# A one-core audio tower on Trainium2: shorter lags between the stages of attention, and its end written out as a list

## The chip, the cores and the metric

The kernel runs on one core of a Trainium2 chip. A core has TensorE (PE in the rows; PEld is its weight load), VectorE (DVE), ScalarE (ACT), GpSimd (POOL) and SyncE (SP, which here only issues DMAs). Each engine works through its own list of instructions in order, and semaphores join the lists. The metric is the device time of one execution in microseconds (us).

## The reference

The input is 64 clips of 375 frames of 128 features. Patches of 16 frames with a stride of 8 give 46 tokens a clip, 2944 in all. One layer of attention and one of experts follow, each added to its input:

```python
tokens = jnp.einsum('bnpd,edp->bne', patches, Wr) + b
h = tokens
h = h + attention(layernorm(h))     # 8 heads of 16, softmax over the clip's 46 tokens
h = h + experts(layernorm(h))
# experts: softmax over 64 router logits, the 42 largest kept and softmaxed again -> comb
#          h = gelu(x @ w1[e] + b1[e]);  y = h @ w2[e] + b2[e];  out = sum over e of comb[:, e] * y
```

All 64 experts are computed for every token and weighted by `comb`, which is 0 for the 22 that fall out. Arithmetic is float32. The large products are made of three products of high and low halves (`x_hi`, `x_lo` and so on).

## The kernel before

**Tiling.** Two clips are a pair (92 tokens), two pairs a quad (184 tokens, 16 quads), four pairs a group (368 tokens, 8 groups). Features lie on partitions, tokens on columns. `xin` holds one group of raw frames.

**Token stage.** Each of 16 turns `t` embeds half a group. A turn has positions 0 to 4; positions 0 to 3 each hold a `unit` (L517): four transposes of frames of the next group (L472), and six matmuls (L488 to L490). At L633 (TensorE), L832 (ScalarE), L1031 (VectorE) and L426 (GpSimd) the same double loop puts other work between units by its lag behind the turn.

**Attention of quad i**, at turn i + lag: `project_in` (L527, queries, keys and values) and `heads`, `values` on ScalarE at lag 3; `mask` (L389) on GpSimd; `scores` (L548) at lag 4, then `shift` (maximum and subtraction, VectorE L955), `exponents` (ScalarE), `total` (VectorE), `weights_of` (GpSimd L399); `flip` (transposes, L565), `flipped` (ScalarE), `weigh` (L575), `mixed` and `project_out` (L590) at lag 5; `residual` (VectorE L973) at lag 6.

**Normalisation of group g** is `centre` (L494), `square` (ScalarE), `variance`, `plus_eps` (VectorE), `invert` (GpSimd L356), `spread` (L507) and `normal` (VectorE L940). There is one before attention and one before the experts. Both use PSUM bank 4. After the second, `high_part` and `low_part` make the halves of `x`, and `logits` (L612) feeds the routing: on VectorE `route(g, 0)` to `route(g, 3)` (L1004, three rounds of eight largest), `probabilities` and `gates` on ScalarE, `gate_weights` on GpSimd, and `combine(g)` (TensorE L623 and ScalarE L799), which writes 368 columns of `combT`. The table in `second_norm` (L227) gives turn and position of each step; the last three groups have rows of their own. Seven turns (16 to 22) follow the 16 with tokens in them.

**Experts.** `up` (L670) fills a block of up to 512 tokens, GELU runs on ScalarE (L869), VectorE multiplies by `comb` (`mul`, L1058) and makes the low half (`low`, L1069), `down` (L682) adds to six PSUM banks, which start with `b2` times `comb` (L719). `comb` goes through DRAM: SyncE writes a third of it (L309) when its groups are in `combT`, waits, and broadcasts its rows (L312). Before the loop come 12 blocks of `up` for expert 0; `down` starts after them. On VectorE the order there is `mul` of third 0, `mul` 1, `low` 0, `mul` 2, `low` 1 and so on.

**Loads.** SyncE issues all: `W_raw`, four pairs of frames (3 DMAs each, L275 to L278) after GpSimd's zeroing of all of `xin` (L329), eight small tensors, the first two experts' weights, then the frames of group 1 on, each pair when `xin` has been read.

Of the kernel before, what the change touches and what calls it, by code (L numbers as in the profile page):

```python
# [11 lines left out]
P = 128  # L12
# [7 lines left out]
def audio_tower(nc, x, tok_W, tok_b, w_qkv, w_out, b_out, w1, b1, w2, b2, router_w, router_b, out):  # L20
# [9 lines left out]
    GP = 4  # L30
# [22 lines left out]
    with ExitStack() as ctx:  # L53
# [16 lines left out]
        parity_mask = sb("parity_mask", [PN, 2, HD])  # L70
# [32 lines left out]
        g_lo = parts_lo[:, 0:2 * TOK].rearrange("p (s n) -> p s n", s=2)  # L103
        WT_AT = GROUPS // 2 * GN
# [20 lines left out]
        sq, diag, xg = (gflat[:, free_at + k * GN:free_at + (k + 1) * GN] for k in range(3))  # L125
        assert free_at + 3 * GN <= 2 * TOK

        at = [0]
# [17 lines left out]
        PT_PS = [ps[:, j, :].rearrange("p (c n) -> p c n", c=4) for j in range(2)]  # L146
# [5 lines left out]
        LN_BANK, TOKEN_BANK = 4, 5  # L152
# [16 lines left out]
        s_const = sem("s_const")  # L169
        s_bias = sem("s_bias")  # L170
# [41 lines left out]
        EMBED_TURNS = 2 * GROUPS  # L212
        TURNS = EMBED_TURNS + 7

# [4 lines left out]
        def embedded(t):  # L219

            return (t // 2, t % 2 * 4) if t < EMBED_TURNS else None

        def first_norm(t):

            return t // 2 - 1 if t % 2 == 0 and 0 <= t // 2 - 1 < GROUPS else None

        def second_norm(g, what):  # L227

            late = {"centre": (18, 0), "square": (18, 1), "variance": (18, 2), "eps": (18, 2), "invert": (18, 2),
                    "spread": (18, 4), "scaled": (18, 4), "x_hi": (18, 4), "x_lo": (18, 4), "logits": (19, 0),  # L230
                    "q0": (19, 2), "exp": (19, 2), "q1": (19, 3), "q2": (19, 4), "gates": (19, 4), "q3": (20, 1), "cw": (20, 1)}
            if g == GROUPS - 3:
                return late[what]
            late = {"centre": (19, 2), "square": (19, 3), "variance": (19, 3), "eps": (19, 4), "invert": (19, 4),
                    "spread": (20, 0), "scaled": (20, 0), "x_hi": (20, 1), "x_lo": (20, 1), "logits": (20, 1),
                    "q0": (20, 2), "exp": (20, 3), "q1": (20, 4), "q2": (21, 1), "gates": (21, 1), "q3": (21, 2), "cw": (21, 2)}
            if g == GROUPS - 2:
                return late[what]
            late = {"centre": (21, 0), "square": (21, 0), "variance": (21, 1), "eps": (21, 1), "invert": (21, 1),
                    "spread": (21, 3), "scaled": (21, 3), "x_hi": (21, 3), "x_lo": (21, 3), "logits": (21, 4),  # L240
                    "q0": (21, 4), "exp": (21, 4), "q1": (22, 0), "q2": (22, 1), "gates": (22, 1), "q3": (22, 2), "cw": (22, 2)}
            if g == GROUPS - 1:
                return late[what]
            at, pos = {"centre": (8, 4), "square": (9, 0), "variance": (9, 0), "eps": (9, 0), "invert": (9, 0),
                       "spread": (9, 2), "scaled": (9, 2), "x_hi": (9, 3), "x_lo": (9, 4), "logits": (9, 3),
                       "q0": (9, 3), "exp": (9, 4), "q1": (10, 0), "q2": (10, 2), "gates": (10, 3), "q3": (11, 1), "cw": (11, 4)}[what]
            return 2 * g + at, pos

        def due(t, pos, what):

            return [g for g in range(GROUPS) if second_norm(g, what) == (t, pos)]

        COMBINED = {16: (0, 1), 17: (2,), 18: (3,), 20: (4,), 21: (5,)}
        COMB_BANK = (6, 7, 5, 6, 5, 6, 5, 2)
        LAST_COMBINED = (0, 1)

        block = ctx.enter_context(nc.Block())
# [7 lines left out]
        def _(sp):  # L265
# [14 lines left out]
            for p in range(GP):  # L280
                frames(0, p)
# [845 lines left out]
```

## Time and profile before

| | us |
|---|---|
| median of three runs (1330.38 to 1333.28) | 1331.72 |
| the profiled execution | 1330.83 |
| its span | 1329.1 |
| outside the span | 1.7 |
| TensorE busy in the span | 1272.7 (96%) |
| VectorE | 1108.8 (83%) |
| ScalarE | 949.9 (71%) |
| GpSimd | 331.4 (25%) |
| mean of one `mul`, one `high`, one `low` | 1.33, 1.02, 1.24 |
| broadcast of a third of `comb` (448 KB), issue to landing | 4.5 |

The page cuts the span in 40 slices of 33.2 us and gives the busy share in tenths, with the clock granted to TensorE:

```profile
PE   5999998669999999999999999999999999999998
DVE  3456765548999999999999999999999999999997
ACT  2455543347878888787878887878788887888786
PEclk8999997659999999999999999999999999999999
```

The first slice is the start, slices 2 to 6 are the token turns, 7 to 9 the end of attention and the entry into the experts. From slice 10 on the experts run evenly. A share is an average: what a change in a stage is worth is read from that stage.

### The profile page before, as it was taken

How to read it: one execution, taken by the hardware profiler on the slowest of the kernel's cores; microseconds unless marked ns; L12 is line 12 of the kernel's file. 1: busy time of each engine (PE TensorE's matmuls, PEld its weight loads, DVE VectorE, ACT ScalarE, POOL GpSimd, SP SyncE). 2: the span in 40 equal slices, each digit the busy share in tenths (PEclk: the TensorE clock that was granted, in tenths of full speed). 3: DMA queues.
4: the chain of work that ended last, by engine and by line, in shares of the span. 5: the costliest groups of instructions: out<-in, count | busy, mean ns of one | idle time of the engine just before them, and what ended most of it. 6: DMA issues, size and time to landing. Idle time of an engine off the chain costs nothing.

```text
span 1329.1 us, 21737 instructions
## 1 busy us (share of the span) xinstructions
PE 1272.7 (96%) x6828; PEld 1050.7 (79%) x6828; DVE 1108.8 (83%) x1349; ACT 949.9 (71%) x1437; POOL 331.4 (25%) x296
## 2 busy tenths in 40 slices
PE   5999998669999999999999999999999999999998
PEld 4888875447888888888888888888888888888886
DVE  3456765548999999999999999999999999999997
ACT  2455543347878888787878887878788887888786
POOL 3234433311222222222222222222222222222220
PEclk8999997659999999999999999999999999999999
DMA  5322100043333333333333333333233333333321
GB/s 171 98 71 66 29 1 1 1 122 104 111 107 107 107 107 107 107 107 111 118 116 123 116 107 107 107 107 107 107 107 107 112 121 117 122 114 107 107 99 46
DMA packets 44850, 129.69 MB, mean 98 GB/s; under 512 B 4818, under 2 KB 32786, under 8 KB 36754
## 3 DMA queue, kind: packets, MB, share of 16 engines
q1 hardware_dynamic: 44818, 129.26, 29.7%
q8 instruction: 21, 0.34, 0.1%
q14 instruction: 11, 0.09, 0.0%
HBM read 126.98 MB, written 2.26 MB: 97 GB/s over the span
## 4 chain that ended last, share of the span: by engine, by line
PE 92%; DVE 3%; ACT 2%; SPq 1%; issue 1%; POOL 1%; DMA 0%; DVEq 0%; ACTq 0%; POOLq 0%
PE ps L689 13%; PE ps L679 13%; PE ps L678 13%; PE ps L680 13%; PE ps L691 13%; PE ps L690 13%; PE ps L488 2%; PE ps L472 1%; PE ps L489 1%; PE ps L490 1%; PE ps L544 1%; PE ps L561 1%; PE ps L496 1%; PE ps L572 1%; PE ps L510 1%
## 5 line engine op out<-in xcount | busy, mean ns | idle before, releaser
L869 ACT ACTIVATE gbuf<-ps,b_col 128x512 f32<-128x512 f32 (+1 forms) x768 | 511.8, 666 | 200.6 <-PE ps L680 200.3
L1066 DVE TENSOR_TENSOR gbuf<-gbuf,cbuf 128x1024 f32<-128x1024 f32 (+1 forms) x384 | 511.5, 1332 | 73.2 <-ACT gbuf L869 62.6
L1073 DVE TENSOR_TENSOR parts_lo<-gbuf,parts_hi 128x1024 fp32r<-128x1024 f32 (+1 forms) x384 | 475.1, 1237 | 6.1 <-ACT parts_hi L878 6.1
L878 ACT ACTIVATE parts_hi<-gbuf 128x1024 fp32r<-128x1024 f32 (+1 forms) x384 | 390.3, 1017 | 4.0 <-DVE gbuf L1066 4.0
L689 PE MATMUL ps<-parts_lo,w_hi 128*128 128x512 f32 (+1 forms) x768 | 299.6, 390 | 0.7 <-DVE parts_lo L1073 0.7
L679 PE MATMUL ps<-x_hi,w_lo 128*128 128x512 f32 (+1 forms) x768 | 295.0, 384 | 0.0
L680 PE MATMUL ps<-x_hi,w_hi 128*128 128x512 f32 (+1 forms) x768 | 294.5, 383 | 0.0
L678 PE MATMUL ps<-x_lo,w_hi 128*128 128x512 f32 (+1 forms) x768 | 294.0, 383 | 0.1
L691 PE MATMUL ps<-parts_hi,w_hi 128*128 128x512 f32 (+1 forms) x768 | 293.5, 382 | 0.0
L690 PE MATMUL ps<-parts_hi,w_lo 128*128 128x512 f32 (+1 forms) x768 | 293.0, 382 | 0.0
L379 POOL TENSOR_TENSOR pool_tick<-eps_cols 128x1 f32<-128x1 f32 x62 | 12.0, 193 | 768.1 <-PE ps L691 768.1
L689 PEld LDWEIGHTS ps<-parts_lo,w_hi 128*128 128x128 f32 x768 | 144.1, 188 | 46.3 <-DVE parts_lo L1073 22.0
L678 PEld LDWEIGHTS ps<-x_lo,w_hi 128*128 128x128 f32 x768 | 144.9, 189 | 28.3 <-ACT gbuf L869 2.6
L679 PEld LDWEIGHTS ps<-x_hi,w_lo 128*128 128x128 f32 x768 | 144.8, 188 | 26.1
L680 PEld LDWEIGHTS ps<-x_hi,w_hi 128*128 128x128 f32 x768 | 144.7, 188 | 25.7
L691 PEld LDWEIGHTS ps<-parts_hi,w_hi 128*128 128x128 f32 x768 | 144.1, 188 | 25.2
L690 PEld LDWEIGHTS ps<-parts_hi,w_lo 128*128 128x128 f32 x768 | 144.2, 188 | 24.1
L382 POOL TENSOR_TENSOR w_lo<-w_raw,w_hi 128x512 fp32r<-128x512 f32 x64 | 136.0, 2124 | 5.1
L380 POOL CAST w_hi<-w_raw 128x512 fp32r<-128x512 f32 x64 | 92.7, 1449 | 10.1 <-DMA w_raw<-in_L_ffn_w 10.1
L931 DVE TENSOR_TENSOR parts_lo<-ps,parts_hi 128x376 fp32r<-128x376 f32 x64 | 34.2, 540 | 59.2 <-ACT parts_hi L752 58.9
L752 ACT ACTIVATE parts_hi<-ps 128x376 fp32r<-128x376 f32 x64 | 30.6, 487 | 27.7 <-PE ps L472 27.2
L796 ACT ACTIVATE cbuf<-ps 128x512 f32<-128x512 f32 x32 | 17.4, 596 | 37.8 <-PE ps L572 37.8
(125 smaller groups left out, 885.6 us busy)
## 6 DMA issues: line engine op xcount, KB each, us to landing
cbuf<-comb_scratch SPq DMA_DIRECT2D x62, 1472.0 KB, 6.4
w_raw<-in_L_ffn_w SPq DMA_DIRECT2D x128, 128.0 KB, 5.9
gbuf<-in_x SPq DMA_DIRECT2D x32, 256.0 KB
gbuf<-in_x SPq DMA_DIRECT2D x32, 112.0 KB
cbuf<-comb_scratch SPq DMA_DIRECT2D x4, 512.0 KB, 4.7
out_y<-cbuf SPq DMA_DIRECT2D x5, 256.0 KB, 2.8
W_raw<-in_L_tok_W SPq DMA_DIRECT2D x1, 1024.0 KB, 4.9
cbuf<-comb_scratch SPq DMA_DIRECT2D x2, 448.0 KB, 4.5
```

The lines of the kernel that those rows point to most:

```text
L380: pool.tensor_copy(w_hi[:, slot, :], w_raw[:, slot, :]).then_inc(w_hi_done, 1)
L382: pool.tensor_tensor(w_lo[:, slot, :], w_raw[:, slot, :], w_hi[:, slot, :].bitcast(F32), ALU.subtract).then_inc(w_split, 1)
L678: pe.matmul(o, w_hi[:, slot, cols], x_lo[:, s:s + n], start=True, stop=False)
L679: pe.matmul(o, w_lo[:, slot, cols], x_hi[:, s:s + n], start=False, stop=False)
L680: pe.matmul(o, w_hi[:, slot, cols], x_hi[:, s:s + n], start=False, stop=True).then_inc(up_done, 1)
L689: pe.matmul(o, w_hi[:, slot, cols], g_lo[:, gs, s:s + n], start=False, stop=False, skip_group_check=True)
L690: pe.matmul(o, w_lo[:, slot, cols], g_hi[:, gs, s:s + n], start=False, stop=False, skip_group_check=True)
L691: mm = pe.matmul(o, w_hi[:, slot, cols], g_hi[:, gs, s:s + n], start=False, stop=last, skip_group_check=True)
L869: act.activation(gbuf[:, gs, s:s + m], ps[:, 6 + t % 2, 0:m], ACT.Gelu, bias=b1_col[:, b, :]).then_inc(gelu_done, 1)
L878: act.activation(g_hi[:, gs, s:s + n], gbuf[:, gs, s:s + n], ACT.Copy).then_inc(hi_done, 1)
L1066: dve.tensor_tensor(gbuf[:, gs, s:s + n], gbuf[:, gs, s:s + n], cbuf[:, cs, s:s + n], ALU.mult).then_inc(mul_done, 1)
L1073: dve.tensor_tensor(g_lo[:, gs, s:s + n], gbuf[:, gs, s:s + n], g_hi[:, gs, s:s + n].bitcast(F32), ALU.subtract).then_inc(lo_done, 1)
```

## The change

The head, the order of the token turns and everything up to the experts' loop change; the loop itself and the output do not.

- **Head.** VectorE zeroes only the padding of `xin`; GpSimd makes `ident` first and TensorE waits for that alone. Pairs 1 and 3 of group 0 are issued from ScalarE's queue. The frames of group 1 stand ahead of the first experts' weights. `parity_mask` is gone.
- **Lags.** `scores`, `shift` and `exponents` go to lag 3, `flip`, `weigh`, `project_out` and `residual` to lag 4. The second normalisation of group g and its routing come two turns earlier (`centre` in turn 2g + 6 in place of 2g + 8), and groups 0 to 4 are all in the formula. `combine` of groups 0 to 2 stands in the token turns; `b1` is transposed in turn 1.
- **End of attention.** In place of seven turns each engine has a list. The last three groups have their second normalisation in `xn`, and groups 5 and 7 in PSUM bank 5; the last three quads' `flip` writes banks 6 and 7.
- **Routing.** On VectorE `route(5, 1)` to `route(7, 3)` stand behind the normalisation of group 7 with nothing between; on ScalarE `gates(5)`, then `probabilities` and `gates` of 6 and 7 stand ahead of the first GELU; the second expert's weights are split by GpSimd between `gate_weights` of 6 and 7. `combine(6)` and `combine(7)` follow the sixth and the twelfth `up`.

```diff
-            for p in range(GP):
-                frames(0, p)
+            for p in range(0, GP, 2):
+                frames(sp, 0, p)
...
+            for p in range(GP):
+                sp.wait_ge(s_xt, 2 * p + 2)
+                frames(sp, 1, p)
             for e in range(2):
                 weights(e, e)
...
-            pool.memset(gflat[:, 0:GP * STRIDE * D], 0.0).then_inc(s_xzero, 1)
+            dve.memset(xin[64:96, :, (T - N * STRIDE) * D:], 0.0).then_inc(s_xzero, 1)
...
+        NORM_AT = {"centre": (6, 4), "square": (7, 0), "variance": (7, 0), "eps": (7, 0), "invert": (7, 0),
+                   "spread": (7, 2), "scaled": (7, 2), "x_hi": (7, 3), "x_lo": (7, 4), "logits": (7, 3),
...
-                        if quad(t, 4) is not None:
-                            scores(t - 4)
+                    if pos == 2 and quad(t, 3) is not None:
+                        scores(t - 3)
...
+            project_in(QUADS - 3)
+            first_centre(Z)
+            second_centre(Z - 2)
+            variance(Z, ln, LN_BANK, sq)
+            flip(QUADS - 4)
+            second_variance(Z - 2)
+            scores(QUADS - 3)
+            weigh(QUADS - 4)
+            spread(Z, ln, LN_BANK, diag)
+            project_out(QUADS - 4)
+            second_spread(Z - 2)
+            project_in(QUADS - 2)
+            logits(Z - 2)
+            flip(QUADS - 3)
+            project_in(QUADS - 1)
+            scores(QUADS - 2)
+            weigh(QUADS - 3)
+            project_out(QUADS - 3)
+            combine(Z - 4)
+            second_centre(Z - 1)
+            flip(QUADS - 2)
+            scores(QUADS - 1)
+            weigh(QUADS - 2)
+            second_variance(Z - 1)
+            project_out(QUADS - 2)
+            combine(Z - 3)
+            second_spread(Z - 1)
+            logits(Z - 1)
+            flip(QUADS - 1)
+            weigh(QUADS - 1)
+            project_out(QUADS - 1)
+            second_centre(Z)
+            second_variance(Z)
+            second_spread(Z)
+            logits(Z)
+            combine(Z - 2)
...
+            second_normal(Z)
+            for q in range(1, 4):
+                route(Z - 2, q)
+            for g in (Z - 1, Z):
+                for q in range(4):
+                    route(g, q)
...
+            gate_weights(Z - 1)
+            pool.wait_ge(s_tok, GROUPS)
+            split(1, 1, 0)
+            gate_weights(Z)
...
+            gates(Z - 2)
+            combine(Z - 2)
+            for g in (Z - 1, Z):
+                probabilities(g)
+                gates(g)
```

SyncE's queue in the head, before. The last two small tensors (`b_raw`, `b_sb`), the experts' weights (`w_raw`), then the first frames of group 1 (`gbuf<-in_x`, in the loop):

```order
L288 DMA b_raw<-in_L_ffn_b 128x128
L288 DMA b_sb<-in_L_ffn_b 64x128
L290 DMA w_raw<-in_L_ffn_w 128x256
L291 DMA w_raw<-in_L_ffn_w 128x2x128
L290 DMA w_raw<-in_L_ffn_w 128x256
L291 DMA w_raw<-in_L_ffn_w 128x2x128
L296 UNCONDITIONAL_BRANCH
L296 ISA
L275 ISA
L275 DMA gbuf<-in_x 64x1x1024
L276 ISA
L276 DMA gbuf<-in_x 28x1x1024
```

And now:

```order
L284 DMA b_raw<-in_L_ffn_b 128x128
L284 DMA b_sb<-in_L_ffn_b 64x128
L265 DMA gbuf<-in_x 64x1x1024
L266 DMA gbuf<-in_x 28x1x1024
L268 DMA gbuf<-in_x 2x896
L265 DMA gbuf<-in_x 64x1x1024
L266 DMA gbuf<-in_x 28x1x1024
L268 DMA gbuf<-in_x 2x896
L265 DMA gbuf<-in_x 64x1x1024
L266 DMA gbuf<-in_x 28x1x1024
L268 DMA gbuf<-in_x 2x896
L265 DMA gbuf<-in_x 64x1x1024
```

The four weight loads have moved behind the frames of group 1, which now follow the small tensors at once.

ScalarE's queue from the last high half (`x_hi`) to the first GELUs, before. L806 and L808 are `probabilities` of group 7, L823 its `gates`, L801 `combine`, L869 GELU:

```order
L815 ACTIVATE x_hi<-gbuf 128x368
L806 ACTIVATE rflat<-rflat 128x192
L808 ACTIVATE rflat<-rflat 128x3x64
L801 ACTIVATE combT_sb<-ps 64x368
L823 ACTIVATE rflat<-rflat 128x64 x3
L801 ACTIVATE combT_sb<-ps 64x368
L869 ACT_TABLE_LOAD
L869 ACTIVATE gbuf<-ps,b_col 128x512 x2
L801 ACTIVATE combT_sb<-ps 64x368
L869 ACTIVATE gbuf<-ps,b_col 128x512 x3
L869 ACTIVATE gbuf<-ps,b_col 128x384
```

And now, where L880 and L882 are `probabilities`, L897 `gates`, L875 `combine`, L986 GELU:

```order
L889 ACTIVATE x_hi<-xn 128x368
L897 ACTIVATE rflat<-rflat 128x64 x3
L875 ACTIVATE combT_sb<-ps 64x368
L880 ACTIVATE rflat<-rflat 128x192
L882 ACTIVATE rflat<-rflat 128x3x64
L897 ACTIVATE rflat<-rflat 128x64 x3
L880 ACTIVATE rflat<-rflat 128x192
L882 ACTIVATE rflat<-rflat 128x3x64
L897 ACTIVATE rflat<-rflat 128x64 x3
L986 ACT_TABLE_LOAD
L986 ACTIVATE gbuf<-ps,b_col 128x512 x5
L986 ACTIVATE gbuf<-ps,b_col 128x384
```

Between the last high half and the first GELU stood one group's probabilities and gates; now three gates and two probabilities stand there.

## Rows read from the trace of the kernel before

**Rows 1.** Windows by stage (each engine: busy us, instructions; then granted clock).

```profile
0.00:22.85 22.85, 6.62 (x48) 6.04 (x49) 6.77 (x13) 6.90 (x13) 10.33 (x28) 0.86 0.59 173
22.85:26.70 3.85, 3.85 (x17) 3.77 (x18) 0.55 (x1) 0.91 (x2) 0.00 (x0) 0.51 0.59 183
26.70:199.54 172.84, 168.25 (x1670) 144.67 (x1670) 98.93 (x260) 82.71 (x189) 59.96 (x54) 0.98 0.21 57
199.54:278.79 79.25, 54.02 (x436) 36.42 (x435) 41.54 (x195) 27.65 (x66) 25.55 (x27) 0.65 0.06 17
278.79:308.69 29.90, 25.42 (x83) 16.30 (x84) 16.07 (x52) 17.58 (x27) 2.51 (x2) 0.76 0.33 92
```

**Rows 2.** Timeline of the start: SyncE's load issues, and TensorE.

```profile
18.59 0.59 SPq L275 DMA_DIRECT2D gbuf<-in_x  x1
...
22.85 0.86 PE L472 MATMUL ps<-ident,gbuf 94*128 94x94 f32 x4 [7.63 <-DMA gbuf<-in_x]
```

**Rows 3.** Timeline, last token turn: the wait for the second normalisation.

```profile
195.50 0.59 PE L616 MATMUL ps<-rb_sb,ones_row 1*128 1x192 f32 x2 [1.36 <-DVE gbuf L942]
```

**Rows 4.** Timeline, one routing step on VectorE beside GpSimd.

```profile
122.84 1.42 POOL L394 TENSOR_TENSOR cbuf<-cbuf,quarter_mask 128x736 f32<-128x736 f32 x1 [3.07 <-ACT cbuf L774]
123.01 1.28 DVE L1015 TENSOR_SCALAR rflat<-rflat 128x3 f32<-128x3 f32 x1
```

**Rows 5.** Chain of waits at the end of attention (start us, us, what).

```profile
228.25 1.43 PE ps L561 x16
229.68 0.91 PE ps L538 x2
...
231.20 1.18 PE ps L544 x16
...
242.28 0.94 DVE cbuf L959
...
249.49 1.56 PE ps L496 x2
...
252.80 1.09 ACT cbuf L796 x2
...
255.31 1.39 PE ps L503 x8
...
257.91 0.98 PE ps L593 x2
...
258.90 1.61 PE ps L510 x2
...
261.13 1.00 PE ps L616 x2
...
263.61 1.72 PE ps L572 x8
...
274.62 1.01 POOL inv L359
```

**Rows 6.** Timeline after the last normalisation.

```profile
278.25 0.54 DVE L942 TENSOR_TENSOR gbuf<-gbuf,ps 128x368 f32<-128x368 f32 x1 [0.26 <-PE ps L510]
...
281.36 0.36 DVE L1008 TENSOR_REDUCE rflat<-ps 128x3 f32<-128x192 f32 x1 [2.57 <-PE ps L619]
...
284.87 1.28 ACT L869 ACT_TABLE_LOAD   x1
...
287.81 0.18 DVE L1027 RECIPROCAL rflat<-rflat 128x3 f32<-128x3 f32 x1
...
290.17 0.78 PE L678 MATMUL ps<-x_lo,w_hi 128*128 128x512 f32 x1
...
290.55 0.47 ACT L801 ACTIVATE combT_sb<-ps 64x368 f32<-64x368 f32 x1 [2.98 <-PE ps L629]
...
293.79 0.83 SPq L312 DMA_DIRECT2D cbuf<-comb_scratch  x2
...
299.50 5.20 PE L719 MATMUL ps<-combT_sb,b_sb 64*128 64x512 f32 x12
```

More of the change, by code:

```diff
@@ L219, in embedded @@
         def embedded(t):
-            return (t // 2, t % 2 * 4) if t < EMBED_TURNS else None
+            return t // 2, t % 2 * 4
         def first_norm(t):
[L225 to L247, printed above, removed]
@@ L645, in _ @@
-                    if pos == 1 and first_norm(t) is not None:
-                        variance(first_norm(t), ln)
-                    if pos == 3 and first_norm(t) is not None:
-                        spread(first_norm(t), ln)
-                    for g in due(t, pos, "variance"):
-                        variance(g, l2)
-                    for g in due(t, pos, "spread"):
-                        spread(g, l2)
+                    if pos == 0 and quad(t, 3) is not None:
+                        project_in(t - 3)
@@ new lines, in _ @@
+                    if pos == 0 and first_norm(t) is not None:
+                        first_centre(first_norm(t))
+                    for g in due(t, pos, "variance"):
+                        second_variance(g)
+                    if pos == 1 and quad(t, 4) is not None:
+                        flip(t - 4)
+                    if pos == 1 and first_norm(t) is not None:
+                        variance(first_norm(t), ln, LN_BANK, sq)
+                    for g in due(t, pos, "spread"):
+                        second_spread(g)
@@ L653, in _ @@
+                    if pos == 2 and quad(t, 4) is not None:
+                        weigh(t - 4)
+                    if pos == 2 and quad(t, 3) is not None:
+                        scores(t - 3)
+                    if pos == 3 and first_norm(t) is not None:
+                        spread(first_norm(t), ln, LN_BANK, diag)
+                    if pos == 3 and quad(t, 4) is not None:
+                        project_out(t - 4)
                     for g in due(t, pos, "logits"):
                         logits(g)
+                    for g in due(t, pos, "combine"):
+                        combine(g, t - 2)
@@ L743, in _ @@
         def _(act):
+            act.wait_ge(s_xzero, 1)
+            for p in range(1, GP, 2):
+                frames(act, 0, p)
             for c in range(4):
@@ L859, in _ @@
[L859 removed]
+                    if pos < 4 and embedded(t)[0] + 1 < GROUPS:
                         frames_hi(embedded(t)[0] + 1, embedded(t)[1] + pos)
```

405 lines of the change are left out of this document (245 added, 160 removed).

## The prediction

> **What bounds the kernel now.** I read the page first (busy shares, the 40 slices), then the windows by stage, then the timeline and the chain of waits inside the stages that the change touches. The page says that TensorE is busy for 96% of the span, but the slices show where it is not: in the first, and in slices 7 to 9. The windows put numbers on that [rows 1]. Up to 22.85 us TensorE has 6.6 us of work. From 26.70 to 199.54, the token turns, it is busy for 168.3 of 172.8 us at a granted clock of 0.98, so TensorE's own work sets the pace. From 199.54 to 278.79, the end of attention, it is busy for 54.0 of 79.3 us, at a clock of 0.65: waits between engines set the pace there, and half of TensorE's speed is away as well (the levels are 1.2 and 2.4 GHz). From 278.79, the end of the last normalisation, to 308.69, where `down` of expert 0 is finished and the even loop begins, are 29.9 us. What follows is untouched, so the change in time is the change in where that point falls. I call the end of the token turns E (199.5), the end of the last normalisation R (278.8), and the entry into the loop L (308.7).
>
> **The head.** TensorE's wait of 7.63 us at 22.85 is for the frames of group 1 [rows 2]. Their first DMA was issued at 18.59, behind 12 frame loads, eight small tensors and four weight loads, so 4.3 us pass from that issue to the first transpose. In the new order SyncE has 6 frame loads and the 8 small ones ahead of it: 14 of 24 DMAs that took from 4.3 to 18.6 us in all, some 8.3 us, and they start about 3 us earlier since SyncE no longer waits for the large zeroing. That would be at about 9.6. The first pair of group 0 must also have been transposed, which I put at 10.5. So the first transpose of group 1 comes at about 15, and the low halves of group 0 on VectorE are done at the same time. That saves 7.8 us. In the first 3.85 us after the wait the clock was 0.51 [rows 1]; with hardly any idle time ahead this may stay at the high level, worth up to 1.9 us. I take 8.7. The bounds: 3, if the frames land no sooner because everything shares the DMA engines (busy for 0.59 of the head already) [rows 1], and 10.
>
> The profile shows the DMA engines at 0.59 in this stretch, neither idle nor full [rows 1]. The Trainium skill (DMA: Bandwidth & Descriptors, "Issuing engines are not separate DMA queues") says that DMAs started by different engines run on the same 16 engines and interleave, and that a second issuing engine saves only sequencer time. By that rule ScalarE's two pairs bring little and only the reordering counts; by the opposite view two queues would double the rate. My sum needs neither, and the low bound above stands for the rule.
>
> **Work moved into the token turns.** The shorter lags put one more quad's `scores`, `flip`, `weigh` and `project_out`, one more second normalisation with `logits`, and three `combine`s ahead of E. In the chain the durations are, at the low clock: scores 1.43, flip 1.72, weigh 0.8 (part of the 2.6 from 255.31 to 257.91), project_out 0.98, centre 1.56, variance 1.39, spread 1.61, logits 2.48 (261.13 to 263.61) [rows 5]; for a `combine` I take 0.85, as long as a weigh. The sum is 14.5, and at the high clock half of it, 7.3 us. All of it is on the path, since TensorE sets the pace there. Waits: 4.5 us in the turns before (172.8 less 168.3), of which the wait for the second normalisation is one, with 1.36 us [rows 3]. Now the inversion of group g + 1 (GpSimd) stands behind `weights_of` and `mask`, and its input behind `route(g, 3)`, in odd turns 9 to 15. I estimate 1 us of wait in each, in place of the old waits: no net change to +3. The chain exponents, total, weights, flip now has to fit from position 3 of one turn to position 1 of the next, about 5.5 us from the end of `scores` against 8.7 us of TensorE's own work in between, so it is covered; if the cover goes, see the second rival. E comes at 199.5 - 8.7 + 7.3 + 0.4 = 198.5.
>
> **The end of attention.** Each engine's list is walked with the durations of the chain [rows 5], at the low clock. Steps of VectorE and ScalarE without a row there are estimates from its 0.94 for half a shift and 1.09 for two copies: exponents 0.8, total 1.2, squares 0.9, residual 0.5, mixed 0.3. First part: up to `scores` of quad 14 TensorE has 3 project_in (each from 229.68 to 232.38, 2.7), 2 centres, 2 variances, 2 flips, 1 scores, 1 weigh, 2 spreads, 1 project_out, 1 logits: 8.1 + 3.1 + 2.8 + 3.4 + 1.4 + 0.8 + 3.2 + 1.0 + 2.5 = 26.3, and 1.4 for the scores themselves, 27.7. VectorE runs beside it and is a little earlier. Second part, to the end of `scores` of quad 15: shift 1.9 (two steps of 0.94), exponents 0.8, total 1.2, weights 1.4 (as the GpSimd step of rows 4), flip 1.7, scores 1.4, and 1.2 for the centre of group 6 in front of the flip: 9.6. Third, to `residual` of quad 15: shift and exponents 2.7, flipped 1.1, square 1.0, variance 1.4, project_out 1.0 and residual 0.5, total of eps and invert 2.1 (invert begins at 274.62; from there to the spread 1.9), spread 1.6, normal 0.5, logits 2.5, flip 1.7, flipped 1.1, weigh 0.8, mixed 0.3, project_out 1.0, residual 0.5: 19.8. Last, the normalisation of group 7: centre 1.6, squares 0.9, variance 1.4, eps and invert 2.1, spread 1.6, normal 0.5: 8.1. In all 65.2 us with the clock low throughout. With the clock high throughout TensorE's pieces halve, and the other engines' steps then hold it up, above all `total(13)` behind `route(4, 3)` on VectorE; the same walk gives 48. The old stretch had 0.65 [rows 1], which is 30% of the time at the high level; the new list is denser at first. I take 60, near the upper end: R at 258.5. The old stretch took 79.3, so 19 us go here; two turns' worth of waits disappear, and the routing of groups 5 to 7 with them.
>
> **What comes back after it.** That routing is only moved. Before, R to the first GELU was 286.15 - 278.79 = 7.4 us (the GELU follows the table load at once) [rows 6]: logits, one subtraction, probabilities, gates. Now VectorE has, from R, steps 1 to 3 of group 5: a whole route is 281.36 to 287.99, 6.6 us [rows 6], less 1.2 for step 0 and probabilities, 5.4. Then ScalarE does `combine(5)` ahead of `probabilities(6)`, +0.9. Route 6: 6.6. Step 0 of group 7, its probabilities, and up to its inverse: 2.0. Gates 1.1, table load 1.3. Sum 17.3. In rows 4 a VectorE step on three elements takes 1.28 us, more than twice a step on 368 columns (0.54) [rows 6]. It began at 123.01, and it ended when GpSimd's step of 1.42 us did, at 124.3. `split(1)` now falls into route 7, so I add 0.7: first GELU at R + 18.0, 10.6 later than before, while TensorE stands still with two blocks done.
>
> The Trainium skill (SBUF — State Buffer, "Who interferes with whom") states that the port pair of VectorE and GpSimd is an exclusive lock, so that the second to start blocks fully; rows 4 agree. By it the 0.7 would be up to 1.9 us, by free sharing none.
>
> From there: the third block of `up` starts 0.75 later; from it to the last block took 9.33 (290.17 to 299.50) [rows 6]; `combine(6)` in between 0.5: R + 28.6. Only then comes `combine(7)`, which before stood ahead of the third block: +1.0, so `combT` is whole at R + 29.6. The `b2` products (5.2 us) [rows 6] can start, but the third third of `comb` must be written (291.02 to 293.79, 2.8) and broadcast (4.5): R + 36.9. VectorE waits for it in `mul` 2, with `low` 1 queued behind, for which TensorE's third `down` waits: 36.9 + 1.3 + 1.2 = 39.4. Two blocks of `down` at 0.67 ((308.69 - 304.70) / 6) would hide beside the next `mul` and `low`, 39.4 + 1.3 + 1.2 = 41.9, and the last two take 1.3. L is at R + 43.2, against R + 29.9 before: 13.3 us come back. Before, the same broadcast lay beside the last `up` blocks and `b2`. The bounds are 10 and 16, by how much of the port and clock losses occurs.
>
> **Sum.** L = 198.5 + 60 + 43.2 = 301.7, 7.0 before 308.7. In parts: head -8.7, moved work and waits +7.7, end of attention -19.3, experts' entry +13.3. The profiled execution of 1330.83 becomes 1323.8; it lies 0.9 below the median of 1331.72, which becomes **1324.7**.
>
> **Rivals.**
> First, the faster one: the denser list keeps TensorE's clock high. For it: in the old stretch it was high for 30% of the time. Against: that stretch falls to the low level after waits of 2 us, and such waits remain (quad 14 and 15 each wait for softmax). With 48 in place of 60: 1312.7.
> Second, the slower one: the token turns become bound by the engines beside TensorE. The place is turns 7 to 15, where VectorE now carries routing in every turn, as total, route, eps and shift in one row. VectorE is busy for 98.9 of 172.8 us in that stage now [rows 1], which speaks against; single steps of 1.3 us beside GpSimd [rows 4] and the 1.36 wait [rows 3] speak for. It decides from 0.8 us a turn more over nine turns, which eats the 7.0. At 1.4 us a turn it costs 12.6: 1337.3.
> Third, the head is held by the DMA engines: gain 3 in place of 8.7, or 1330.4, no change that can be told. 0.59 busy speaks against, the shared engines for.
> That the change does not do what it says is hardly possible at the head; in the turns it could be, as in the second rival.
>
> **Numbers.** Forecast 0.55, first rival 0.13, second 0.17, third 0.15. Within 0.2% (2.7 us) of 1331.7 is about what a measurement can tell from no change. Faster by more: 0.9 of the forecast, all of the first, a quarter of the third: 0.66. Slower: nearly all of the second and 0.02 of the rest: 0.18. Same: 0.16. The forecast's own range is 1318 to 1331 (clock at the end of attention and the entry's bounds); with the rivals' edges 1315 to 1335.
>
> **What would show it.** In the profile after: the first transposes of group 1 at 15; E near 198.5, with no wait over 1.5 us in a turn; R near 258.5 and a clock near 0.65 between; VectorE without a gap from R to R + 19, and the first GELU at R + 18; a wait of TensorE of some 8 to 10 us between the second and third block of `up`, and another of 3 to 4 us behind the `b2` products; the loop from then on as before. The prediction is wrong if E is over 203, if R - E is below 53 or above 66, or if the stretch from R to L is not near 43.

## The result, and the profile after

The changed kernel took 1321.61 us (median of 4, 1320.25 to 1321.99) against 1331.36 us for the kernel before on the same chip (4 runs): a ratio of 0.9923, 95% interval 0.9906 to 0.9940, or 9.8 us less. Run again later, unaltered, it took 1318.60 us against 1332.49 us: 0.9892, 0.9877 to 0.9908. The two intervals overlap by a hair; by the two medians its gain is 10 to 14 us. The forecast was 1324.7.

First the windows by stage, cut where the prediction cuts: the head, the token turns to E, the end of attention to R, the entry into the expert loop to L. Columns as in [rows 1].

```profile
0.00:18.53 18.53, 7.97 (x48) 7.16 (x49) 7.57 (x14) 7.22 (x13) 4.22 (x19) 0.88 0.92 214
18.53:195.20 176.67, 175.66 (x1774) 152.10 (x1775) 104.82 (x310) 92.02 (x205) 64.81 (x62) 0.98 0.21 60
195.20:255.24 60.04, 39.76 (x346) 27.64 (x346) 20.28 (x68) 18.81 (x44) 20.29 (x19) 0.70 0.07 23
255.24:298.74 43.50, 29.60 (x84) 18.78 (x85) 28.31 (x132) 20.40 (x35) 5.34 (x6) 0.63 0.21 63
```

Against [rows 1] the first transposes of group 1 come at 18.53 (22.85), E at 195.20 (199.54), R at 255.24 (278.79), L at 298.74 (308.69). So the head gave 4.3 us, the turns took 176.7 us as before (22.85 to 199.54 is 176.7 too) though they hold more work, the end of attention shrank by 19.2, and the entry grew by 13.6: 9.95 in all. From L to the end of the span are 1021.5 us against 1020.4; over all profiles of this document that stretch, which no kernel changes, takes 1020.3 to 1021.6, so this 1 us is scatter.

The head, which answers to [rows 2]: the first issue for group 1 by SyncE, TensorE's transposes of group 0's second half, VectorE's `centring`, and the first transposes of group 1.

```profile
11.44 0.54 SPq L265 DMA_DIRECT2D gbuf<-in_x  x1
...
14.13 2.77 PE L488 MATMUL ps<-ident,gbuf 94*128 94x94 f32 x16 [2.07 <-DMA gbuf<-in_x]
...
17.92 0.28 DVE L1065 TENSOR_TENSOR centring<-ident,ones_mean 128x128 f32<-128x128 f32 x1
...
18.53 0.86 PE L488 MATMUL ps<-ident,gbuf 94*128 94x94 f32 x4 [1.63 <-DMA gbuf<-in_x]
```

The issue is early (18.59 before), but the data are 7.1 us behind it, where 4.3 was measured before. In the window of that stretch the last two numbers (DMA share, GB/s) show full engines, against 0.60 and 167 before.

```profile
10.00:20.00 10.00, 5.79 (x39) 5.35 (x40) 5.51 (x11) 4.63 (x10) 0.00 (x0) 0.70 1.01 213
```

VectorE is close behind the data. Ahead of the first turn TensorE also waits for `centring`, which VectorE makes behind the low halves of group 0. It ended at 18.20, 0.3 us before the transposes of group 1 began.

The end of attention, TensorE's timeline: the longest waits, and the last spread.

```profile
212.80 1.97 PE L589 MATMUL ps<-ident,cbuf 128*128 128x128 f32 x8 [3.41 <-POOL cbuf L399]
...
222.23 0.98 PE L610 MATMUL ps<-cbuf,wout_sb 128*128 128x184 f32 x2 [2.56 <-ACT cbuf L864]
...
231.03 0.84 PE L603 MATMUL ps<-cbuf 128*32 128x46 f32 x32 [3.83 <-ACT cbuf L870]
...
253.06 1.59 PE L526 MATMUL ps<-xn,ones_sq 92*128 92x368 f32 x2 [2.21 <-POOL xn L354]
```

Each wait is a softmax or a normalisation in the chain, and the matmuls behind these are slow (the eight flips take 1.97 us at 212.80 where eight in a token turn take 1.04).

After the last normalisation, which answers to [rows 6]: the third of the three `gates`, the table load and the first GELU on ScalarE.

```profile
270.87 1.10 ACT L897 ACTIVATE rflat<-rflat 128x64 f32<-128x64 f32 x3 [0.97 <-DVE rflat L1133]
271.99 1.28 ACT L986 ACT_TABLE_LOAD   x1
273.29 1.27 ACT L986 ACTIVATE gbuf<-ps,b_col 128x512 f32<-128x512 f32 x2
```

On TensorE the third up block waits for it:

```profile
274.03 0.79 PE L749 MATMUL ps<-x_lo,w_hi 128*128 128x512 f32 x1 [9.38 <-ACT gbuf L986]
```

The GELU stands 18.05 us behind R (7.4 before) and TensorE has waited 9.38 us. That is where the greater part of the 19.2 us went again.

### The profile page after: what moved, and what is told of

Its sections match the earlier page's. It is cut to its first block, busy times and chain, and to the rows that moved or that the text cites. A ratio compares the mean times of both kernels' runs of the same rounds, so it can differ in the third digit from the quotient of the medians.

```text
span 1320.2 us, 21731 instructions
## 1 busy us (share of the span) xinstructions
PE 1268.5 (96%) x6828; PEld 1050.2 (80%) x6828; DVE 1105.9 (84%) x1350; ACT 953.0 (72%) x1437; POOL 328.2 (25%) x292
## 3 DMA queue, kind: packets, MB, share of 16 engines
q1 hardware_dynamic: 44566, 128.49, 29.6%
HBM read 126.98 MB, written 2.26 MB: 98 GB/s over the span
## 4 chain that ended last, share of the span: by engine, by line
PE 94%; DVE 2%; ACT 1%; DMA 1%; POOL 1%; issue 0%; SPq 0%; DVEq 0%; ACTq 0%
PE ps L760 14%; PE ps L750 13%; PE ps L762 13%; PE ps L751 13%; PE ps L749 13%; PE ps L761 13%; PE ps L504 2%; PE ps L488 2%; PE ps L505 2%; PE ps L506 2%; PE ps L560 1%; PE ps L589 1%; PE ps L577 1%; PE ps L512 1%; DMA gbuf<-in_x 1%; PE ps L519 1%
## 5 line engine op out<-in xcount | busy, mean ns | idle before, releaser
L986 ACT ACTIVATE gbuf<-ps,b_col 128x512 f32<-128x512 f32 (+1 forms) x768 | 512.3, 667 | 202.2 <-PE ps L751 202.0
L399 POOL TENSOR_TENSOR cbuf<-cbuf 128x736 f32<-128x736 f32 x16 | 22.8, 1424 | 76.8 <-DVE cbuf L1089 76.8
```

The lines of the kernel that those rows point to most:

```text
L986: act.activation(gbuf[:, gs, s:s + m], ps[:, 6 + t % 2, 0:m], ACT.Gelu, bias=b1_col[:, b, :]).then_inc(gelu_done, 1)
```

## Experiments

Eleven runs were made in three sets, each with its own runs of the kernel before (medians 1332.64, 1332.49, 1333.27). The profiled executions are laid out by the same points (us; G is the first GELU):

```
                 time     ratio   interval        E      R      G      L
before           -        1       -               199.5  278.8  286.2  308.7
changed          1321.61  0.9923  0.9906-0.9940   195.2  255.2  273.3  298.7
after_again      1318.60  0.9892  0.9877-0.9908   193.6  254.4  272.4  297.8
head_alone       1327.78  0.9961  0.9948-0.9975   195.3  276.3  283.7  306.0
one_queue        1319.05  0.9896  0.9881-0.9911   193.0  253.8  271.9  296.2
small_late       1318.95  0.9901  0.9886-0.9916   192.2  252.2  270.2  295.6
q3_late          1320.96  0.9911  0.9898-0.9925   195.2  255.5  273.6  298.7
before_q3        1327.37  0.9956  0.9943-0.9969   193.4  273.4  280.8  303.9
slack_dve        1327.49  0.9963  0.9949-0.9977   200.5  262.1  280.2  305.3
slack_pos4       1325.09  0.9938  0.9925-0.9951   198.6  259.3  277.4  302.5
tail_mixed       1307.15  0.9808  0.9795-0.9821   194.5  253.8  260.8  284.2
all_four         1302.92  0.9774  0.9760-0.9787   191.3  253.7  260.7  281.6
warm             1292.47  0.9696  0.9683-0.9710   192.2  244.1  250.1  270.1
```

The changed kernel and its repetition differ by 1.6 us at E; that is how far a single profile can be trusted.

### The head alone

```diff
-            pool.memset(gflat[:, 0:GP * STRIDE * D], 0.0).then_inc(s_xzero, 1)
+            dve.memset(xin[64:96, :, (T - N * STRIDE) * D:], 0.0).then_inc(s_xzero, 1)
...
+            for p in range(GP):
+                sp.wait_ge(s_xt, 2 * p + 2)
+                frames(sp, 1, p)
             for e in range(2):
                 weights(e, e)
```

> The kernel before with the new head alone: the small zeroing on VectorE, the identity built first, frames of group 0 issued by SyncE and ScalarE, frames of group 1 ahead of the four weight loads; old lags, old end of attention. Theory: the head is held by bandwidth, since up to the first transposes of group 1 the patch weights (1.05 MB), the frames of two groups' worth of loads and the small tensors have to pass through DMA engines that are full from 10 us on (share 1.01, 213 GB/s, in the changed kernel). Then the first transpose of group 1 stands at 18.5 (22.85 before), and all of that, 4.3 us, reaches the end: 1331.4 - 4.3 = 1327.1. Rival, the forecast's own sum: the order of issues decides, 15 us and 8.7 us saved: 1322.7. Second rival: the gain of the head is eaten in the old token turns, whose waits (4.5 us in 172.8) come from the second normalisation and grow when the rest is earlier: under 2 us saved, 1330.

Measured: 4.9 us less (interval 3.3 to 6.9), E at 195.3. The first embedding of group 1 starts at 18.93 (23.43 before), and the window of 10 to 20 us reads as in the changed kernel:

```profile
10.00:20.00 10.00, 5.91 (x39) 5.48 (x40) 5.30 (x12) 4.43 (x10) 0.00 (x0) 0.67 1.02 208
```

The transposes ahead of it stand at 18.36, and the profile names VectorE's `centring` (17.98 to 18.26) as what released them, not the frames. In this profile 2.7 of the 4.2 us at E are left at L, since the end of attention took 81.0 us in place of 79.3; by the timed runs 3.3 to 6.9 arrive. The theory's size stands, and the forecast's 8.7 falls. E is the same with and without the new lags (195.3 and 195.2): on balance the moved work cost nothing.

### One issuing queue

```diff
-            for p in range(0, GP, 2):
+            for p in range(GP):
                 frames(sp, 0, p)
...
-            for p in range(1, GP, 2):
-                frames(act, 0, p)
```

> The changed kernel, with all twelve frame loads of group 0 issued by SyncE in a row and none by ScalarE. Theory: the DMA engines are the limit, so the same bytes arrive at the same time: the last transposes of group 0 move by under 1 us (the last issue comes some 1.5 us later), the first of group 1 stays at 18.5, and the time is the changed kernel's, 1321.6 within 1. Rival: the second issuing engine is what gained the 4.3 us of the head: then most of them come back, 1324 to 1326.

Measured: 1319.05, the same as the changed kernel's repetition (1318.60), no slower than the changed kernel. TensorE's timeline: group 0's frames arrive in order of pairs, the last transposes of it start at 13.67, where the changed kernel's whole second half starts at 14.13.

```profile
13.67 0.86 PE L488 MATMUL ps<-ident,gbuf 94*128 94x94 f32 x8 [0.67 <-DMA gbuf<-in_x]
17.40 0.54 PE L488 MATMUL ps<-ident,gbuf 94*128 94x94 f32 x4 [2.86 <-DMA gbuf<-in_x]
```

The second queue brings nothing. The first load of group 1 was issued at 13.27 here, 1.8 us later than in the changed kernel, and its transposes began 4.1 us behind it, near the forecast's 4.3, with the DMA engines at a share of 0.73 from 10 to 20 us (1.01 there). What paid in the head is then the order of the loads or their earlier start (the first frames are issued at 1.50 in place of 4.35); no run separates the two.

### Small tensors later

```diff
-            for dst, src in small:
-                sp.dma_start(dst, src).then_inc(s_small, 16)
             for p in range(GP):
                 sp.wait_ge(s_xt, 2 * p + 2)
                 frames(sp, 1, p)
+                if p == 1:
+                    for dst, src in small:
+                        sp.dma_start(dst, src).then_inc(s_small, 16)
```

> The changed kernel, with the eight small tensors (about 0.5 MB) issued behind the first two pairs of frames of group 1 in place of ahead of them; ScalarE and VectorE wait for them at turn 1 in place of before turn 0. Theory (bandwidth): what stands ahead of the first frames of group 1 shrinks by 0.4 to 0.5 MB of the 3.4 MB, at 215 GB/s some 2 us, so their first transpose comes at 16 to 16.5 and the time is 1319.5. Rival (order and latency: the frames are issued when the first pair of group 0 has been transposed, at 11.4, and take what they take from there, 7 us, however little is ahead): no change, 1321.6. Third: the wait only moves to the later pairs of group 1, whose frames are behind the small tensors now: between 1320.5 and 1321.6, with a new wait of TensorE inside turn 0.

Measured: the first transposes at 16.66, 1.9 us earlier (1.3 earlier than in the repetition, 17.92), about as bandwidth says, and L at 295.6, 2.1 before that of the repetition. But the frames no longer set that point:

```profile
16.66 0.51 PE L489 MATMUL ps<-ident,gbuf 94*128 94x94 f32 x4 [1.80 <-DVE centring L1066]
```

VectorE's chain does, which itself began earlier because the second half of group 0 was transposed at 13.34 in place of 14.13. The time, 1318.95, shows no gain against 1318.60 in the other set. The profiles can't settle it: that of the repetition is of its slowest execution (1321.06), that of this kernel of its fastest (1318.37), a difference as large as the 2.1 us at L. So a gain in time is not shown.

### The last quarter of the routing back where it was

```diff
-                   "q0": (7, 3), "exp": (7, 4), "q1": (8, 0), "q2": (8, 1), "gates": (8, 2), "q3": (9, 0), ...
+                   "q0": (7, 3), "exp": (7, 4), "q1": (8, 0), "q2": (8, 1), "gates": (8, 2), "q3": (9, 2), ...
```

> The changed kernel, with one entry of the table of positions altered: the last quarter of the routing of groups 0 to 3 stands at position 2 of its turn, directly in front of the second normalisation of the next group but one on VectorE, as in the kernel before, in place of position 0. Theory: the waits of TensorE for the second normalisation (3.6 of the 4.5 us of waits in the old token turns, none in the new ones) came from this neighbour, a routing step of 2.13 us beside GpSimd at 192.15 in the trace of before. Four turns are touched, so some 2.5 to 4 us of waits come back, TensorE's wait for VectorE in front of the logits shows again, and the time is 1321.6 + 3 = 1324.6. Rival: the old waits came from the position of scores and flips on TensorE, and the new order has slack for both: no change within 1 us, 1321.6.

Measured: 1320.96 against 1318.60 beside it (ratios 0.9911 and 0.9892, intervals overlapping, so the time alone can't tell 3 us from none); E at 195.2, as the changed kernel. The trace decides. TensorE has no wait in front of the logits, only 0.9 us of short waits in front of input projections. The last of the moved steps on VectorE, and the normalisation behind it:

```profile
187.20 0.36 DVE L1140 SCALAR_TENSOR_TENSOR rflat<-rflat 128x192 f32<-128x192 f32 x1
...
189.81 0.54 DVE L1059 TENSOR_TENSOR gbuf<-gbuf,ps 128x368 f32<-128x368 f32 x1 [1.65 <-PE ps L526]
```

So my theory fell in this form: in the new order the step fits in front of the normalisation, where VectorE stood idle for 3.64 us in the changed kernel and still does for 1.65. It takes 0.36 us, not 2.13; neither of GpSimd's two steps of 1.42 us runs beside it.

### The same step in the kernel before

```diff
+            if what == "q3" and g < GROUPS - 4:
+                return 2 * g + at, pos + 1
             return 2 * g + at, pos
```

> The kernel before, with one position altered: the last quarter of the routing of groups 0 to 3 stands one position later in its turn, so that on VectorE it comes behind the second normalisation of the next group and not ahead of it. Nothing else. Theory: the old token turns waited for exactly this (3.6 of their 4.5 us of waits stand in front of the logits, released by VectorE's second normalisation), and each such wait is followed by matmuls at the low clock (0.83 and 0.86 granted in the slices 170 to 180 and 190 to 200, 1.00 elsewhere), so the waits and up to 3 us of slow matmuls go: the token turns end 3.6 to 6.6 us earlier, and the time is 1332.5 - 5 = 1327.5. This is what let the moved work cost nothing in the changed kernel. Rival: the normalisation is late because of GpSimd's inversion and TensorE's spread, and the routing step only fills that time: no change, 1332.5.

Measured: 5.9 us less (interval 4.1 to 7.6), with one number changed. E comes at 193.4, 6.1 earlier. VectorE and GpSimd in the kernel before, ahead of the wait of [rows 3]:

```profile
191.26 1.41 POOL L394 TENSOR_TENSOR cbuf<-cbuf,quarter_mask 128x736 f32<-128x736 f32 x1
192.15 2.13 DVE L1022 SCALAR_TENSOR_TENSOR rflat<-rflat 128x192 f32<-128x192 f32 x1
192.63 1.43 POOL L404 TENSOR_TENSOR cbuf<-cbuf 128x736 f32<-128x736 f32 x1
...
194.91 0.54 DVE L942 TENSOR_TENSOR gbuf<-gbuf,ps 128x368 f32<-128x368 f32 x1
```

and in this experiment, VectorE's same two lines of code, now in the other order:

```profile
188.49 0.54 DVE L944 TENSOR_TENSOR gbuf<-gbuf,ps 128x368 f32<-128x368 f32 x1 [1.34 <-PE ps L512]
...
190.29 0.36 DVE L1024 SCALAR_TENSOR_TENSOR rflat<-rflat 128x192 f32<-128x192 f32 x1
```

The pair of `mask` and `weights_of` on GpSimd (191.26 to 194.06) lay beside the routing step, which took 2.13 us in place of 0.36, with the normalisation queued behind it. The windows of the kernel before show the second half of the price in the granted clock:

```profile
170.00:180.00 10.00, 10.00 (x105) 8.44 (x105) 6.33 (x21) 5.31 (x12) 2.86 (x3) 0.83 0.01 2
```

The same ten microseconds of this experiment have 1.00 (as the stretch from 190 on, 0.86 before):

```profile
170.00:180.00 10.00, 10.00 (x110) 8.04 (x110) 8.24 (x33) 4.98 (x12) 5.55 (x6) 1.00 0.00 0
```

The waits were three (1.10, 1.10 and 1.36 us); the low clock is seen behind the second and third, not behind the first (1.00 from 140 to 160). The turns from 26.70 on, which stand against the third line of [rows 1]:

```profile
26.70:193.40 166.70, 165.67 (x1671) 142.34 (x1669) 95.56 (x260) 82.26 (x188) 59.12 (x53) 1.00 0.21 59
```

TensorE's idle time went from 4.6 to 1.0 us and its busy time from 168.25 to 165.67 for the same work: 3.6 us of waiting and 2.6 us of slower matmuls make the 6.1.

### More load on VectorE in the token turns

```diff
+                    if pos == 3 and t >= 7:
+                        dve.memset(xtra[:, :], 0.0)
                     if pos == 3 and first_norm(t) is not None:
                         first_normal(first_norm(t))
```

> The changed kernel, with one VectorE instruction more at position 3 of each of turns 7 to 15, a memset of 128 x 1200 elements into a buffer that nothing reads: nine of about 1.2 us, 10.8 us of VectorE's time in all. It asks how far the token turns are from being bound by VectorE (the second rival of the forecast, which was to decide from 0.8 us a turn). Theory: VectorE is busy for 5.3 to 8.1 of 10 us there and TensorE without a gap, so nearly all of it is hidden: the token turns end at most 2 us later, 1321.6 to 1323.6. Rival: the turns are at the edge, and what is added beyond 0.3 us a turn comes out at the end: 8 us, 1329.6.

Measured: 8.9 us slower than the kernel beside it; E 5.3 to 6.9 later. A memset took 1.06 us with 0.2 before it, 11.3 us in all, so half or more of it came out. The rival holds: the turns have little slack, although no wait showed. TensorE's group of the input projection has the new wait (last column: idle time before it, and its releaser):

```profile
L555 PE MATMUL ps<-xn,wqkv_sb 128*128 128x184 f32 x26 | 6.5, 330 | 3.7 <-DVE hT L1096 3.7
```

The same load at the end of the turn's list:

```diff
+                    if pos == 4 and t >= 7:
+                        dve.memset(xtra[:, :], 0.0)
                     if pos < 4 and embedded(t)[0] + 1 < GROUPS:
```

> The changed kernel with the same nine memsets of 1.06 us on VectorE as in the run in which they stood ahead of the residual (token turns 5.3 to 6.8 us longer), now at the end of the turn's list, behind the residual. Theory: what was tight there is the path from the residual of a quad to the input projection of the turn after next, which the new lags shortened to one turn (TensorE waited 3.7 us for it there); behind the residual the same load delays the sum of the next softmax only, which has cover: the token turns end under 2 us later, time within 3 of the changed kernel beside it, 1319 to 1323. Rival: VectorE's total is what binds, wherever it stands: again 7 us and more, 1326 and up.

Measured: 1325.09 (ratio 0.9938 against 0.9963 at position 3), by the ratios still 2 to 6 us slower than the changed kernel (its two sets); E 3.4 to 5.0 later. The wait is at another place, the spread of the second normalisation:

```profile
L527 PE MATMUL ps<-gbuf,ones_sq 92*128 92x368 f32 x24 | 9.8, 489 | 2.4 <-POOL gbuf L355 2.4
```

Neither theory is whole: the position decides which chain is late and a third of the size, but both chains had less slack than the 1.26 us added a turn: the waits that came are 0.9 us each at position 3 and 0.6 us at position 4, in four turns each.

### Routing between the last normalisations

VectorE's list (TensorE's, ScalarE's and GpSimd's follow it: `combine` of groups 5 and 6 around the last variance, that of group 7 behind the second up block):

```diff
+            route(Z - 2, 1)
             shift(QUADS - 1)
             total(QUADS - 1)
             residual(QUADS - 2)
             second_eps(Z - 1)
+            route(Z - 2, 2)
             second_normal(Z - 1)
+            route(Z - 2, 3)
+            for q in range(3):
+                route(Z - 1, q)
             residual(QUADS - 1)
+            route(Z - 1, 3)
             second_eps(Z)
             second_normal(Z)
-            for q in range(1, 4):
-                route(Z - 2, q)
-            for g in (Z - 1, Z):
-                for q in range(4):
-                    route(g, q)
+            for q in range(4):
+                route(Z, q)
```

> The changed kernel, with the routing of groups 5 and 6 put back between the last normalisations, where VectorE is idle for 3.6, 2.8, 3.7, 7.7, 4.1 and 3.7 us in a row: the steps of group 5 behind the softmax of quad 13 and around the normalisation of group 6, those of group 6 while the weights of quad 15 are flipped. Only group 7 is routed behind the last normalisation. The combination of group 5 and 6 on TensorE and ScalarE moves ahead of the last spread, that of group 7 ahead of the third up block. Theory: the 13.6 us between the last normalisation and the loop (43.5 against 29.9 before) are the price of that placement and nothing else. Then the last normalisation ends at 255.2 to 256.5, the first GELU stands 7.4 to 8 us behind it, the loop is entered some 30 us behind it at 286, and the time is 1321.6 - 12.5 = 1309. Rival: routing steps in front of the last normalisations hold them up, each by a step of 1 to 2 us, 4 us in all: 1313. Second rival: the entry is bound by the write and broadcast of the routing weights whatever the order: half of it, 1315 to 1318.

Measured: 1307.15, by the medians 11.5 to 14.5 less than the changed kernel. The windows to R and to L:

```profile
194.49:253.80 59.31, 40.12 (x352) 27.51 (x352) 31.19 (x147) 22.25 (x54) 21.28 (x21) 0.73 0.08 23
253.80:284.16 30.36, 24.18 (x77) 15.99 (x78) 16.00 (x51) 16.50 (x25) 4.33 (x4) 0.81 0.28 91
```

VectorE carries 10.9 us more before R (31.19 against 20.28) and R does not move: the whole routing of two groups fits into its idle times. R to L is 30.4 us in place of 43.5, the 29.9 of the kernel before within half a microsecond. The placement of the routing, with the gates and `combine`s that follow it, cost the change 13 us.

### All four edits

Two of them are new here: `COMBINED = {(0, 3): GROUPS - 1}`, and both head edits together.

> The changed kernel with four edits at once: the routing of groups 5 and 6 between the last normalisations; the combination of group 7 behind the fourth up block in place of the second, where TensorE waited 5.71 us for it with the GELU results already there for 2.6; all frames of group 0 issued by SyncE; the small tensors behind two pairs of frames of group 1. Theory, adding up: 14.5 for the routing (1307.1 against 1321.6), 2.6 for the combination, and in the head 17.4 - 15.4 = 2 on top of the 3 that either head edit gives alone, since frames of group 0 then arrive in order (done at 14.2) and those of group 1 have nothing ahead of them: 1321.6 - 14.5 - 2.6 - 5 = 1299.5. Rival: the head edits both buy the same 3 us, since VectorE's low halves of group 0 or the transfer itself hold the first transposes at 16.7: 1301.5. Second rival: the later combination only delays the broadcast of the last third, whose chain (write 2.8, broadcast 4.5) then ends last: no gain from it, 1302 to 1304.

Measured: 1302.92. R to L is 27.9 (30.4), since TensorE no longer stands 5.71 us in front of the third up block, only 2.51:

```profile
261.41 0.80 PE L751 MATMUL ps<-x_lo,w_hi 128*128 128x512 f32 x1 [2.51 <-ACT gbuf L987]
264.58 0.85 PE L666 MATMUL ps<-ident,W_raw 128*64 128x128 f32 x3 [0.25 <-POOL W_raw L418]
```

That is near the 2.6 expected. The first transposes of group 1 stand at 15.51 (15.4 expected), again released by VectorE's `centring`. E comes at 191.3, 3.2 earlier than in the run before, but R only 0.1: the end of attention took 62.4 in place of 59.3, at a clock of 0.67 in place of 0.73. TensorE is busy there for 43.4 us (last windows of this part) in place of 40.1 with the same instructions, so what the head gained, slower matmuls took back; the 1299.5 was missed by 3.4. Why the clock fell further here is open.

### Transposes into the waits

```diff
+            def fill(n, bank):
+                for _ in range(n):
+                    pe.transpose(ps[:, bank, 0:P], ident[:, :], ident[:, :])
...
+            fill(22, 6)
             flip(QUADS - 3)
...
+            fill(26, 5)
             weigh(QUADS - 2)
```

> The kernel with all four edits (1302.9), with transposes of the identity that nothing reads (143 of 128 columns, 0.13 us each at the high clock) put into TensorE's waits behind the token turns: ahead of the flips, weighs, projections, spreads and logits that waited, and 20 ahead of the third up block. Theory: the low clock of that stretch (0.50 to 0.77 from 200 on) follows TensorE's idle times of 1.2 to 3.8 us; with them filled the clock stays high and every matmul of the chain halves: from the end of the token turns to the end of the last normalisation 52 in place of 62.4 us, and 1302.9 - 10 = 1293. Rival: the clock does not stay up, or the fills, each placed by a wait measured at the low clock, run into the chain and cost what they save: within 2 us of 1302.9, or slower.

Measured: 1292.47, 10.5 less. The windows of the same two stretches, of all four edits and then with the fills:

```profile
191.28:253.70 62.42, 43.42 (x353) 30.16 (x352) 31.35 (x147) 22.33 (x54) 21.28 (x21) 0.67 0.09 24
253.70:281.62 27.92, 24.77 (x78) 16.11 (x79) 16.06 (x51) 16.58 (x25) 4.34 (x4) 0.77 0.30 93
```

```profile
192.18:244.07 51.89, 43.53 (x475) 34.12 (x475) 31.19 (x147) 22.16 (x54) 21.33 (x21) 1.00 0.07 16
244.07:270.07 26.00, 22.54 (x97) 15.24 (x98) 16.03 (x51) 16.52 (x25) 4.36 (x4) 1.00 0.36 127
```

The granted clock is 1.00 throughout: TensorE is busy for as long as without the fills (43.5 and 43.4 us) though it has 122 matmuls more. The first stretch takes 51.9 us (52 expected). This kernel is 3.0% faster than the one before and 2.0 to 2.3% faster than the changed one. The fills were not run on the changed kernel by itself.

## Why the prediction was right, and where it was not

**The head: mis-sized.** The step that failed is the 4.3 us from issue to transpose, taken over from a head in which the DMA engines had room (0.60). With the loads moved together the engines were full (1.01 at 213 GB/s from 10 to 20 us). The issue came at 11.44, near the 10.5 put down, and the transposes 7.1 us behind it. With the engines at 0.73, as in one_queue, it was 4.1. "14 of 24 DMAs" counts transfers, and what has to pass are bytes: 0.5 MB less ahead gave 1.3 to 1.9 us in small_late. The second half of the step failed too: VectorE's low halves of group 0 were to be "done at the same time", at 15, and were done at 18.0, since the frames of that group also came late. Either alone would have held the first turn. So 4.3 us were gained, not 8.7. My third rival (gain 3) came near this, for a reason I had given 0.15. The Trainium skill (DMA: Bandwidth & Descriptors, "Issuing engines are not separate DMA queues") says that a second issuing engine saves only sequencer time, and one_queue agrees: 1319.05 without it, 1318.60 with it. The clock term, taken as 0.9 of up to 1.9, did not come either: in the 3.87 us from 18.53 on 0.50 was granted, as before.

**The moved work: price somewhat high, gain missed.** What failed is the +0.4 for waits, "in place of the old waits": the term put the old waits and the slow matmuls behind them at no change, and they went. before_q3 shows their size, 6.1 us at E in the old kernel from one routing step set behind the normalisation. Between before_q3 and the changed kernel the idle time of the turns is the same 1.0 us, and TensorE is busy for 6.1 us more (5.2 in the repetition); this is the price of the new work, where the sum had 7.3. So the term is +6.1 - 6.1 = 0 in place of +7.7, and the turns stayed at 176.7. That the reorder removed the same waits is seen in its trace; by what, only in part. It was by more than that step's place, since q3_late did not bring them back: GpSimd's two long steps now stand at the start of a turn, and VectorE has 3.64 us idle in front of the normalisation. Which of the two does it alone was not separated.

**The second rival** (the turns bound by VectorE) did not happen, but was nearer than its argument said: the gain would have been gone with turns 0.8 us longer, and 1.26 us more on VectorE in each (1.06 and the 0.2 before it) made them 0.4 to 0.8 longer. The busy share of VectorE (98.9 of 172.8 us) was no evidence against; the chain through it decides.

**The end of attention: right.** 60 us, a choice between a walk of 65.2 at the low and 48 at the high clock; measured 60.04, at 0.70, and 60.8 at 0.68 in the repetition. The 48 was put to the test by the fills: 51.9 at a clock of 1.00 (with the routing of two groups in it), 4 us over the walk. The first rival's mechanism is real; only it does not come by itself, since waits of 1.6 to 3.8 us remain.

**The entry: right.** GELU at R + 18.05 (18.0), last up at R + 28.2 (28.6), `combT` whole at R + 29.4 (29.6), L at R + 43.5 (43.2), TensorE's wait 9.38 (8 to 10). The wait of 3 to 4 us behind the `b2` products was 2.26 in the repetition, and none in the first profile, where the products took 7.78 us at the low clock in place of 5.20; L - R is 43.5 and 43.4. So the broadcast sets L and the clock of `b2` does not matter. `tail_mixed` shows that the term is wholly the placement of the routing and what hangs on it. The 0.7 for GpSimd beside VectorE was near, too: in the entry the three-element step took 0.69 in place of 0.17 beside the split of the second expert's weights.

```profile
269.55 1.26 POOL L375 TENSOR_TENSOR w_lo<-w_raw,w_hi 128x512 fp32r<-128x512 f32 x1
270.14 0.69 DVE L1133 TENSOR_SCALAR rflat<-rflat 128x3 f32<-128x3 f32 x1
```

**Sum.** -4.3, 0, -19.2, +13.6 against -8.7, +7.7, -19.3, +13.3. The two late terms hold to 0.3 us; the two early ones were wrong by 4.4 and 7.7 with opposite signs. That 1324.7 lies only 3 to 6 us off is in that part luck.

## What to carry to other kernels

Before work is moved behind a chain of waits, lay it into the idle times of its engine inside the chain: here two groups' routing cost nothing between the normalisations and 13 us behind them. A wait of TensorE can have two prices, its own length and slow matmuls behind it (3.6 and 2.6 us in the old turns), so look at the granted clock after it; in a stretch made of waits, work that nothing reads can pay for itself. In a head full of loads add up bytes, not transfers, and don't carry a latency over from engines with room to full ones. Then look for the engine that ends just behind the data.

## What the runs showed that was not expected

- With TensorE's waits filled by 143 transposes of the identity, the granted clock of the end of attention went from 0.67 to 1.00 and the stretch from 62.4 to 51.9 us; the whole span had 0.998.
- A routing step of VectorE on 192 columns took 2.13 us beside two steps of GpSimd in a row, 0.50 in the changed kernel (there beside the end of one) and 0.36 with neither beside it. The Trainium skill's exclusive lock between the two engines (SBUF — State Buffer, "Who interferes with whom") agrees with that: the step ended at 194.28, just behind GpSimd's second (194.06).
- Turns in which TensorE showed no wait at all had less than 1.26 us of slack on VectorE, and with that much added nine turns took 3.4 to 6.9 us more: a profile without waits is no sign of room.
